# A row of maxima sent by a transfer, and a third bank for scores, in an attention and mixture-of-experts kernel

## The edit

The row of maxima goes from its four columns to partition 97 by one strided transfer; the maxima of four heads are kept instead of two. To fit it, the columns of the queries in a score block are taken with a stride of four. The scores use three banks in turn, and only one bank is left for the pieces that PE turns. The reciprocals are copied 32 times side by side by VectorE and turned by four transposes, instead of 16 products of one column each by the identity; ScalarE empties the value bank with the gate's factor on it. Queries and keys are restacked by four transfers per head instead of six, three heads ahead. The large and small loads are issued piece by piece between heads. The fills are dropped, and all positions are new.

```diff
 LAG = 7
-SHIFT = 5
-TAILS = ((0, 2, 1, 3, 8, 10, 5, 8, 12, 14, 16, 17, 20, 21),
...
+TAILS = ((1, 1, 1, 4, 10, 13, 13, 1, 6, 14, 14, 16, 19, 21, 22),
...
-STAT_AT = (2, 10, 30)
-PREP_AT = (3, 25, 32)
-STACKS = (53, 1, 2, 6)
+STAT_AT = (2, 16, 32)
+PREP_AT = (7, 24, 35)
+STACKS = (41, 1, 2, 4)
-SPLITS = (56, 56, 57, 58, 79, 82)
-UP_FILL = (91, 93, 84, 88)
+SPLITS = (56, 58, 61, 73, 76, 90)
+UP_FILL = (90, 91, 83, 89)
 WARM = 22
-FILLS = (20, 38, 0, 30, 7, 13, 1, 53, 16, 4, 57, 2, 121, 66, 104, 175, 135, 218, 203, 241, 179, 276)
-ROWS_AT = (4, 4)
-SMALL_LD = 8
-SUP_LD = 7
-EXP_LD = 16
+AHEAD = 3
+FILLS = ()
+ROWS_AT = (0, 5)
+SMALL_AT = (4, 3, 6, 5, 6, 0, 4, 0, 0, 5)
+SUP_AT = (11, 2, 7, 9)
+EXP_AT = (14, 13, 15)
...
-                for q, (k_src, _) in enumerate(blocks):
-                    sp.dma_start(kst[g % 2][HR * q:HR * q + HR, j, :].bitcast(F32), src[rows, k_src, :].bitcast(F32))\
-                        .then_inc(stk[h], 16)
+                sp.dma_start(kst[g % 2][0:PAIR, j, :].bitcast(F32), src[rows, KH:KL + 1, :].bitcast(F32))\
+                    .then_inc(stk[h], 16)
+                sp.dma_start(kst[g % 2][PAIR:STACK, j, :].bitcast(F32), src[rows, KH, :].bitcast(F32)).then_inc(stk[h], 16)
...
+            def shift_row(h):
+
+                sp.wait_ge(nm_rdy, (h + 1) * NC)
+                if h >= 2 * HG:
+                    sp.wait_ge(t_full, (h - 2 * HG + 1) * NC)
+                sp.dma_start(qst[h // HG % 2][STACK:AUG, h % HG, :].bitcast(F32), negmax[:, h % HG, :].bitcast(F32))\
+                    .then_inc(shift_in[h], 16)
...
+            for h in range(NH):
+                shift_row(h)
...
+                if HG <= h + AHEAD < NH:
+                    restack((h + AHEAD) // HG, (h + AHEAD) % HG)
...
+                elif kind == "outV":
...
+                    nc.scalar.activation(rb[:], ps_v[:], ACT.Copy, scale=tg[:, 0:1]).then_inc(v_free, 1)
...
                     v.reciprocal(rden[:], sums[:, :, :, 0]).then_inc(m_free[b], 1)
+                    dve.wait_ge(m_free[b], u + 1)
+                    v.tensor_copy(dsb[:].rearrange("p (q r) -> p q r", r=HR),
+                                  rden[:].rearrange("p c j -> p (c j)").unsqueeze(2).to_broadcast((P, NC * HG, HR)))\
+                        .then_inc(rep_rdy, 1)
...
-                    wait(pe, nm_rdy, h * NC + c - 1)
-                    mm(ps_s[c % 2][:], qst[g % 2][0:STACK, j, c * P:(c + 1) * P], kst[g % 2][0:STACK, j, :],
+                    wait(pe, nm_rdy, h * NC + c + 1 - NS)
+                    mm(ps_s[(h * NC + c) % NS][:], qst[g % 2][0:STACK, j, c:D:NC], kst[g % 2][0:STACK, j, :],
                        start=True, stop=True).then_inc(s_full, 1)
-                elif kind == "shift":
...
-                    for c in range(NC):
-                        ins = mm(to[0:1, c * P:(c + 1) * P], negmax[:, h % 2, c:c + 1], ident_r[:], start=True, stop=True)
-                    ins.then_inc(m_full, 1)
...
-                        _n, b, u = misc[("shift", h)]
-                        pe.wait_ge(m_free[b], u + 1)
+                        pe.wait_ge(shift_in[h], 16)
...
                 elif kind == "denB":
...
+                    pe.wait_ge(rep_rdy, piece[1] + 1)
                     for c in range(NC):
-                        for j in range(HG):
-                            ins = mm(to[HR * j:HR * j + HR, c * P:(c + 1) * P],
-                                     rden[:, c, j:j + 1].to_broadcast((P, HR)), ident[:], start=True, stop=True)
+                        ins = nc.tensor.transpose(to[:, c * P:(c + 1) * P], dsb[:, c * P:(c + 1) * P], ident[:])
```

More of the change, by code:

```diff
@@ L42 @@
 NBIAS = 2 * NRC + NSC
+PAIR = 2 * HR
 STACK = 3 * HR
 AUG = STACK + 1
+NS = 3
+RESTACK = 4 * 16
 SLOT = 2 * D
@@ L91, in tail, with presums @@
         return [("den", g, 0), ("value", g, 0), ("den", g, 1), ("value", g, 1), ("value", g, 2), ("value", g, 3)] + \
-            [(step, g) for step in ("sums", "denT", "denB", "resid", "stat2", "scale2", "norm2", "low2")]
+            [(step, g) for step in ("outV", "sums", "denT", "denB", "resid", "stat2", "scale2", "norm2", "low2")]
+    def presums(g):
+        return NC if g in FULL else NC - 1
     slots = [[] for _ in range(NH * NC + 30)]
@@ L98, in plan @@
     for h in range(NH):
-        slots[NC * h + SHIFT].append(("shift", h))
         for c in range(NC):
             slots[NC * h + LAG + c].append(("probT", h, c))
-        for c in range(1, NC - 1):
+        for c in range(1, presums(h // HG)):
             slots[NC * h + LAG + c + PRESUM].append(("presum", h, c))
@@ L107, in plan @@
         for at, piece in steps:
-            slots[last + at].append(piece)
+            if piece != ("den", g, 0) or g not in FULL:
+                slots[last + at].append(piece)
         slots[VALS_AT[g]].append(("vals", g))
@@ L113, in plan @@
             slots[PREP_AT[g - 1]].insert(0, ("prep", g))
-    slots[0][:0] = [("stat1", 0), ("prep", 0), ("stack", 0), ("init",)]
+    slots[0][:0] = [("stat1", 0), ("prep", 0), ("stack", 0)]
     for j in range(1, HG):
@@ L148, in plan @@
     return seq
[L151 removed]
+MISC = ("biasT", "vals", "denT", "denB", "norm2", "route1", "route2", "route3")
 class Order:
@@ L158, in __init__ @@
         self.seq = plan()
-        self.misc, uses = {}, [0, 0]
+        banks = 4 - NS
+        self.misc, uses = {}, [0] * banks
         for x in self.seq:
@@ L162, in __init__ @@
                 n = len(self.misc)
-                self.misc[x] = (n, n % 2, uses[n % 2])
-                uses[n % 2] += 1
+                self.misc[x] = (n, n % banks, uses[n % banks])
+                uses[n % banks] += 1
         self.misc_uses = uses
@@ L171, in __init__ @@
         self.units = users
+        self.presums, n = {}, 0
+        for h in range(NH):
+            for c in range(1, NC if h // HG in FULL else NC - 1):
+                n += 1
+                self.presums[h, c] = n
+        self.summed = [max(n for (h, _c), n in self.presums.items() if h // HG == g) for g in range(G)]
 def build(nc, x, ctx_in, g_xattn, g_ffn, Wg, bg, Wgate, bgate, Wup, bup, Wdown, bdown,
@@ L231, in build @@
         tri = sb("tri", [P, NE, NE])
-        negmax = sb("negmax", [P, 2, NC], F32R)
+        negmax = sb("negmax", [P, HG, NC], F32R)
         rden = sb("rden", [P, NC, HG])
@@ L257, in build @@
                       for q in range(2))
-        ps_s = [ps("ps_s0", [P, D]), ps("ps_s1", [P, D])]
+        ps_s = [ps(f"ps_s{b}", [P, D]) for b in range(NS)]
         ps_t = [ps("ps_t0", [P, D]), ps("ps_t1", [P, D])]
         ps_v, ps_d = ps("ps_v", [P, D]), ps("ps_d", [P, D])
-        ps_m = [ps("ps_m0", [P, D]), ps("ps_m1", [P, D])]
-        ps_gu = [ps_s, ps_t]
-        ps_o = [ps_v, ps_d, ps_m[0], ps_m[1]]
+        ps_m = [ps(f"ps_m{b}", [P, D]) for b in range(4 - NS)]
+        ps_gu = [ps_s[0:2], ps_t]
+        ps_o = [ps_v, ps_d] + ps_m + ps_s[2:]
         def shared_bank(k):
@@ L276, in build @@
         stk0 = [sem(f"stk0_{j}") for j in range(HG)]
+        low0 = sem("low0")
         low_rdy, ln1_nb, ln2_nb = sem("low_rdy"), sem("ln1_nb"), sem("ln2_nb")
@@ L281, in build @@
         t_full, t_free, pre_done = sem("t_full"), sem("t_free"), sem("pre_done")
-        m_full, m_free = sem("m_full"), [sem("m_free0"), sem("m_free1")]
-        pv_done, pd_done, d_free, y_done, x2_rdy = (
-            sem(n) for n in ("pv_done", "pd_done", "d_free", "y_done", "x2_rdy"))
+        m_full, m_free = sem("m_full"), [sem(f"m_free{b}") for b in range(4 - NS)]
+        pv_done, pd_done, v_free, d_free, rep_rdy, x2_rdy = (
+            sem(n) for n in ("pv_done", "pd_done", "v_free", "d_free", "rep_rdy", "x2_rdy"))
+        shift_in = [sem(f"shift_in{h}") for h in range(NH)]
         ln2_mv, ln2_rs, n2_rdy, xth_rdy = (sem(n) for n in ("ln2_mv", "ln2_rs", "n2_rdy", "xth_rdy"))
@@ L295, in build @@
         N_SMALL = 10
-        N_ENGINE = [6] + [2] * (HG - 1)
+        N_ENGINE, N_LOW0 = [4] + [2] * (HG - 1), 2
         N_DMA = [0] + [3] * (HG - 1)
@@ L327, in shaped, with y_done @@
             return flat.rearrange("p (k n) -> p k n", k=NC) if len(like.shape) == 3 else flat
+        def y_done(g):
+            _n, b, u = misc[("denB", g)]
+            return m_free[b], u + 1
         def wait(eng, s, n):
@@ L378, in restack @@
                 if j == 0:
                     sp.wait_ge(q_rdy, g)
[L380 to L386, removed]
-                        .then_inc(ld_small, 16)
[L388 to L395, removed]
@@ L397, in _ @@
-            for h in range(HG, NH + 1):
+                sp.dma_start(qst[g % 2][0:PAIR, j, :].bitcast(F32), src[rows, QL:QH + 1, :].bitcast(F32))\
+                    .then_inc(stk[h], 16)
+                sp.dma_start(qst[g % 2][PAIR:STACK, j, :].bitcast(F32), src[rows, QH, :].bitcast(F32)).then_inc(stk[h], 16)
+            def shift_row(h):
[4 more added lines that the diff above has]
+                    .then_inc(shift_in[h], 16)
@@ new lines, in load_small @@
+            def load_small(n):
```

(99 more changed lines are left out.)

49 lines of the change are left out of this document (13 added, 36 removed), and 6 rows, old and new, of the table TAILS.

## What the kernel has to compute

```python
def xattn(q, k, v):                       # q = layernorm(x), k = v = ctx; 8 heads over the 256 ROWS
    qh = q.reshape(b * h, d // h, m)      # per head 32 x 512
    kh = k.reshape(b * h, d // h, -1)
    vh = v.reshape(b * h, c // h, -1)
    qk = einsum('bdm,bdn->bmn', qh, kh) / sqrt(d)
    sm = softmax(qk, axis=-1)             # 512 x 512 per head
    return einsum('bmn,bcn->bcm', sm, vh)
def ffn(x):                               # float32, 512 tokens a core
    w = softmax(top 6 of 8 of (x @ Wg + bg))[:, :6]
    routed = sum_e w[:, e] * ((silu(x @ Wgate[e] + bgate[e]) * (x @ Wup[e] + bup[e])) @ Wdown[e] + bdown[e])
    return routed + silu(x @ Ws_up + bs_up) @ Ws_down + bs_down
x = x + tanh(g_xattn) * xattn(layernorm(x), ctx, ctx)
x = x + tanh(g_ffn) * ffn(layernorm(x))
```

## The kernel as it stood

| | before |
|---|---|
| time, median of 3 runs | 228.48 us (227.98 to 228.73) |
| span of the profiled execution, slowest core | 225.9 us (cores 223.9 to 225.9) |
| busy: PE, PE weight load | 216.9 us (96%), 150.4 us (67%) |
| busy: DVE, ACT, POOL | 110.4 us, 114.9 us, 141.3 us |
| granted clock, die 0, die 1 | 0.985, 0.983 |
| L710, maximum of a score block, x64 | 686 ns each |
| L592, ScalarE's copy of the row of maxima | 0.59 us |
| L890, turning of the maxima, heads 2 to 15 | first start 22.0 us, last 79.7 us |
| loads of x, of ctx, of Ws_up, issue to landing | 4.3, 4.5, 6.8 us |

### Its profile

How to read it: one execution, slowest core, us unless ns; L and a number is a source line. 1 busy time by engine, 2 the same in 40 slices (tenths; PEclk the granted TensorE clock), 3 DMA queues, 4 the chain that set the end, 5 groups by cost and what they waited for, 6 DMA issues and landing times. The chain is left out here.

```text
span 225.9 us, 3440 instructions; the slowest of 8 cores (223.9 to 225.9 us)
## 1 busy us (share of the span) xinstructions
PE 216.9 (96%) x1202; PEld 150.4 (67%) x1202; DVE 110.4 (49%) x205; ACT 114.9 (51%) x200; POOL 141.3 (63%) x134
## 2 busy tenths in 40 slices
PE   7979999999999999999998999999999999999993
PEld 3346643454563553887786888888888888888882
DVE  3677655685777613542963665124224314304404
ACT  4987887985799993536532433333333333333000
POOL 5488757885769997406568398665665665566110
PEclk9985799999999999999999999999999999999999
DMA  6456483434438006999990000000000000000004
GB/s 120 125 182 177 93 252 64 107 75 108 107 99 259 34 3 154 249 268 344 286 266 19 1 3 0 0 0 0 3 0 0 0 3 0 0 0 1 3 0 186
DMA packets 15577, 20.28 MB, mean 90 GB/s; under 512 B 2684, under 2 KB 8856, under 8 KB 15560
## 3 DMA queue, kind: packets, MB, share of 16 engines
q1 hardware_dynamic: 15560, 20.06, 32.1%
HBM read 13.68 MB, written 1.05 MB: 65 GB/s over the span
## 5 line engine op out<-in xcount | busy, mean ns | idle before, releaser
L710 DVE TENSOR_REDUCE negmax<-ps_s 128x1 fp32r<-128x512 f32 x64 | 42.1, 686 | 19.0 <-PE ps_s L881 18.7
L514 POOL TENSOR_TENSOR arena<-probs,arena 128x512 fp32r<-128x512 f32 x30 | 39.2, 1311 | 15.2 <-ACT arena L638 15.2
L638 ACT ACTIVATE arena<-probs 128x512 fp32r<-128x512 f32 x30 | 18.9, 632 | 54.5 <-PE ps_t L823 19.8
L600 ACT ACTIVATE probs<-ps_t 128x512 f32<-128x512 f32 x64 | 36.4, 596 | 11.0 <-PE ps_t L902 10.4
L519 POOL TENSOR_TENSOR arena<-hv,arena 128x512 fp32r<-128x512 f32 x16 | 21.0, 1311 | 25.6 <-DVE arena L808 25.6
L881 PE MATMUL ps_s<-arena 96*128 96x512 f32 x64 | 32.9, 515 | 1.1 <-DVE negmax L710 0.7
L902 PE MATMUL ps_t<-arena 97*128 97x512 f32 x64 | 28.8, 453 | 1.4 <-ACT arena L592 0.9
L492 POOL TENSOR_TENSOR sdn_raw<-probs 128x512 f32<-128x512 f32 x16 | 20.4, 1278 | 7.4 <-ACT probs L600 5.2
L881 PEld LDWEIGHTS ps_s<-arena 96*128 96x128 f32 x64 | 13.4, 209 | 16.6 <-DVE negmax L710 10.7
L821 PE MATMUL ps_t<-xt,arena 128*128 128x512 f32 (+1 forms) x64 | 23.6, 368 | 0.5 <-ACT hv L657 0.5
L821 PE MATMUL ps_s<-xt,arena 128*128 128x512 f32 (+1 forms) x64 | 23.4, 365 | 0.1
(11 more groups left out here) (165 smaller groups left out, 405.7 us busy)
## 6 DMA issues: line engine op xcount, KB each, us to landing
arena<-arena SPq DMA_DIRECT2D x81, 64.0 KB, 2.0
probs<-in_L_ffn_Wgate SPq DMA_DIRECT2D x5, 512.0 KB, 10.2
probs<-in_L_ffn_Wup SPq DMA_DIRECT2D x5, 512.0 KB, 11.2
probs<-in_L_ffn_Wdown SPq DMA_DIRECT2D x5, 512.0 KB, 11.3
xa<-in_x SPq DMA_DIRECT2D x4, 256.0 KB, 4.3
ct<-in_ctx SPq DMA_DIRECT2D x4, 256.0 KB, 4.5
sup_raw<-in_L_ffn_Ws_up SPq DMA_DIRECT2D x1, 1024.0 KB, 6.8
sdn_raw<-in_L_ffn_Ws_down SPq DMA_DIRECT2D x1, 1024.0 KB, 10.9
```

What stands on the lines that cost most here:

```text
L514: gp.tensor_tensor(shaped(w_slot(u)[:, 1, :], src), src, shaped(w_slot(u)[:, 0, :], src).bitcast(F32), ALU.subtract).then_inc(wlo_rdy, 1)
L600: nc.scalar.activation(probs[:, g % 2, h % HG, c, :], ps_t[c % 2][:], ACT.Exp).then_inc(t_free, 1)
L638: nc.scalar.activation(shaped(w_slot(u)[:, 0, :], src), src, ACT.Copy).then_inc(whi_rdy, 1)
L710: v.tensor_reduce(negmax[:, h % 2, c:c + 1], ps_s[c % 2][:], axis=AX.X, op=ALU.max, negate=True)\
```

## A guess before measuring

TensorE was taken to set the time nearly everywhere, so PE work removed from the attention moves everything behind it forward: 13.4 us (6.4, 1.9, 5.1) less 4.5 us gives 8.9 us, to 219.5 us; range 213.5 to 227.0 us.

## On the chip

New time over old: 0.9845, so faster.

| | before | after |
|---|---|---|
| time, median of 4 runs each | 228.23 us (227.91 to 228.73) | 224.84 us (224.28 to 225.91) |
| ratio, 95% interval | | 0.9845 (0.9808 to 0.9881) |
| span of the profiled execution, by core | 223.9 to 225.9 us | 220.8 to 224.1 us |
| mean granted clock of a core | 0.977 to 0.985 | 0.952 to 0.973 |

The account below looks back on a forecast made before the run.

Parts of the forecast that it names:

- products at the length of their row: PE work removed in the attention, at listed durations: turning the maxima 6.4 us, broadcast of reciprocals 1.9 us, 13 fills 5.1 us.
- take off 4.5 us for the clock, the transfers and the other engines: Deduction from the 13.4 us for late row transfers, ScalarE near its limit and a longer low clock, leaving 8.9 us.
- the first low stretch of the clock: Clock of 0.74 in 20:30, which may stay low longer without fills; in the loss case 20 us more, costing 5 us.
- the transfer about fits: Row of maxima: 0.69 us reduction and 2.0 us transfer before the first transposed score four slots later, except behind big loads.
- the sum: PE work taken out of the attention, before about 125 us: turning, broadcast and fills, 13.4 us together.
- the third bank: Third score bank in the attention, said to shorten PE's waits for VectorE's maximum; no size given.
- The strongest case for a loss: Low clock 20 us longer and maxima transfers about 1 us late at ten heads: 230.5 us; chance of slower 0.13.

## Afterwards

### Why the forecast had the direction and missed the size

**The main cause.** The forecast took PE's busy share, 10.00 of 10 us in places, as proof that PE work taken out moves the end forward one for one, and summed 13.4 us. It does not: in the attention PE also waits, in the order of its pieces, for VectorE, ScalarE, GpSimd and transfers, and the time in which it does no work grew as its own work shrank. With the turning of the maxima and the fills both taken out of the kernel before, priced together at 11.5 us, it became only 1.6 us faster (ratio 0.9931, 0.9917 to 0.9946); with the turning alone out, 228.14 to 227.92 us; with the fills alone out, 228.29 to 227.99 us. In the change itself 9.2 us of PE work went and 6.5 us of waiting (slow clock included) came, by the closest spacings in the traces. By the granted clock in 10:50 (0.90 before, 0.82 after) the slow clock can be 3 us of these 6.5 at most, by estimate; how the rest is shared among the engines was not measured. The Trainium skill, "Perfetto Trace Analysis", section "Identifying the Most-Contended Engine", says that the matmul busy share is not a good measure of how close a kernel is to roofline (the chip's peak rate), because products are pipelined. The trace agrees: products listed with 0.39 us start 0.23 us apart, and PE is busy 10.00 us in 60:70 both with 85 products and with 58.

**The step "products at the length of their row", three terms.** The length of a row holds a tail that the next product overlaps: products of 0.39 us start 0.23 us apart. Four turns take 0.33 us and not 0.40, so 5.3 us and not 6.4. The broadcast takes 1.01 us and four transposes 0.35 us, so 2.6 us for four groups and not 1.9. Of the 13 fills only 8 lie behind the first transposed score, 1.9 us and not 5.1, and without them the last transposed score started no earlier (83.8 us, after 83.7). Together that is 9.8 us and not 13.4; 9.2 us of it lie between the first and the last transposed score.

**The step "take off 4.5 us for the clock, the transfers and the other engines".** Too little: of the 9.2 us of work, 6.5 came back as waiting. The forecast feared that the first low stretch of the clock would last longer. It did: in 10:20 the clock was 0.76 in the mean of the cores before and 0.63 after, in 20:30 it was 0.86 and 0.81. Besides, a second low stretch came in 30:50 on cores 3, 4, 6 and 7 (0.83 to 0.91; core 0 has 0.94), where all eight cores have 1.00 before. That taking PE work out brings such stretches is shown by the kernels: without the turning of the maxima four of eight cores had one, without turning and fills three, without the fills alone none, with 13 fills put back into the changed kernel only one. Which core gets one differs.

What such a stretch costs is not shown. Without the turning of the maxima the four cores with it span 225.5 us and the four others 223.2 us, but PE on the four had also idled 1.2 to 3.5 us shortly before it, and on the others 0.5 to 0.9 us. After the change cores 1 and 2, without it, span 220.8 and 221.3 us, and the four with it 222.5 to 224.1 us; these four had waited 1.24 to 1.87 us for the row of maxima just before, cores 1 and 2 0.76 and 0.99. Core 5 has a full clock from 30 to 90 us and spans 223.5 us all the same. For the slowest core, core 3 with 224.1 us, an estimate can be given against core 1, 3.3 us shorter: 1.1 us of longer waiting for the row (1.87 against 0.76), 0.9 us behind the attention, where PE waits for the copy of the reciprocals, and at most 1.8 us by the second low stretch (0.91 in 20 us, so 3.6 us at half the clock). With 13 fills put back seven of eight cores had their full clock in 30:50, but the kernel took 226.02 us. Up to 0.9 us of it goes to the same copy, which was then slow on every core (1.04 to 1.49 us).

The Trainium skill, "TensorE: Matmul & The Clock Gate", section "HAM oscillation — how this bites in real kernels", describes a kernel whose PE waits for transfers between bursts of products and so starts each burst at the low clock. The trace agrees in kind: each of the four cores whose clock fell to 0.50 (1.2 of 2.4 GHz) after 40 us had just waited for a transfer. But core 5 waited 1.65 us and kept its clock.

**The step "the transfer about fits".** Right in its price, 1.9 us to landing where 2.0 were forecast. But it does not always fit: PE's products idle 2.4 to 3.7 us a core for it (its weight loads 3.9 to 5.8 us, for the most part in the same waits). On core 3 the row was issued 1.2 us later than on core 1 at one head, behind a restacking transfer whose issue took 1.50 us instead of 0.58. With the wait for the row taken away the kernel took 223.98 us, 0.9 us less than the change, as other waits took its place.

**What the sum left out: the strided weight load.** To make the transfer contiguous at its end, the weights of a score take every fourth column, and the load rose from 190 to 309 ns, 7.6 us in all. With adjacent columns the kernel took 224.7 us, 0.1 us less (0.8 us less in the mean span of the cores): most of it hides. With the wait for the row gone as well the kernel took 223.22 us, 1.6 us less than the change. The Trainium skill, "SBUF — State Buffer", section "Door 1: The DMA port swizzle (why `[64,N]` ≈ `[32,N]`)", says that SBUF is read in lines of 16 bytes, and that a read which enters a new line each time pays for it; a stride of four floats is 16 bytes, and the trace agrees with its 0.12 us a load. The same passage gives 4 fp32 as how far one can stride for free; if that means a stride of four, the measurement decides against it, 309 ns against 190.

**What the sum left out: the copy of the reciprocals.** The forecast priced only PE's part of the new way. At the last group PE waits for VectorE to copy the reciprocals side by side. On six cores the copy takes 0.43 us; on cores 3 and 5 it lies beside a subtraction on GpSimd and takes 1.49 and 1.46 us, PE idles 0.97 us on core 3, and the rest of the kernel takes 142.6 and 142.5 us instead of 141.7 to 141.8. Core 3 is the slowest core.

**What the sum gave no number: the third bank.** With two score banks in the changed kernel it took 226.76 us, ratio 0.9918 instead of 0.9845, so the bank is worth about 1.7 us of the 3.4, together with the positions made for it. About 0.6 us of this lies behind the attention, where the copy of the reciprocals took 1.14 to 1.18 us on all cores of that kernel instead of 0.43: it is a matter of what happens to stand side by side, and not of the bank itself. Put alone into the kernel before, with the old positions, it cost 4.8 us (233.4 us); PE then waited 3.3 us in two waits on core 1 for the one bank that was left to turning pieces, which points to that bank as the cause.

So about 1.7 us of the 3.4 hang on the bank. That the other 1.7 us come from less PE work would fit the 1.6 us that turning and fills brought out of the kernel before, but is not shown. What stays open: the reciprocals by transposes and the new positions, restacking and loads were not run alone; GpSimd, busy 32 to 34 of 40 us in 50:90 before and after, was not tried as a limit; and which of the waits is the last one in each stretch was not settled, since taking one away brought forward the next. The strongest case for a loss, all the gain spent on a low clock and late transfers, did not come, but both of its causes did, in smaller size.

### What to carry to other kernels

A PE that shows 10 of 10 us busy among waits on other engines is not shown to be the limit: look at the spacing of starts, and price a removal by taking one such piece out, not by its length times its count. On eight cores the time is the slowest core's, so list the clock and the waits of every core in every stretch: less PE work brought some cores a stretch of low clock, and the cores that got one had also waited long for a transfer, so that a comparison of cores alone does not price the clock. An extra PSUM bank for the loop that waits and the positions of the pieces belong together: the bank without the positions lost 4.8 us. Look behind the stretch that an edit touches as well: a copy that came to lie beside another engine's work cost up to 0.9 us in several of these kernels and blurred what they were to show.

### What the runs showed of the hardware

- A weight load of 128 columns of fp32 took 190 ns with adjacent columns and 309 ns with a stride of four (medians of 64 loads; the changed kernel with adjacent columns again 190).
- With the turning of the maxima taken out of PE, a second stretch of low clock came between 30 and 50 us on four of eight cores (0.83 to 0.91 in these 20 us). PE on these four had idled 1.2 to 3.5 us just before it, on the others 0.5 to 0.9 us. In the changed kernel the clock in such a stretch was 0.50 (41:44 of core 6), which is 1.2 GHz.
- VectorE's copy of 16 columns to 512 on 128 partitions took 0.43 us, and 1.46 to 1.49 us where a GpSimd subtraction of 1.27 us had started 0.06 to 0.09 us before it.
- A transfer that gathers 128 x 4 floats into one partition landed in 1.9 us, no later than one of 64 KB (2.2 us in the same kernel, medians).
